# Graph-network set-up: node types as long rows, loads over three queues, gathers without bounds

## What was changed

In `set_up` the node types are loaded as 97 rows of 1024 integers; DVE casts them to floats, PE turns every eighth column in eight transposes, and DVE writes the label signs from PSUM. The loads of edges are split: SP keeps dst and its shifted copies, ACT takes src and edge_type_4, POOL edge_type_3, the weight and two short rows. The weights of the lower half of the partitions are issued by SP, of the upper half by ACT (`load_weights`, whose body is the loop of before). The indices of `src` and `dst` are limited to 99999 by a minimum on DVE. The gathers by label, of `x` and of `h` lose their bounds; the scatters keep theirs. The fills of `xg` and of every `g`, and the wait for them, go.

```diff
-        nt = sb("nt", [P, G, 8], I32)
+        groups = N // 1024
+        part = (N - groups * 1024) // 8
+        nt_rows = sb("nt_rows", [groups, 1024], I32)
+        nt_f = sb("nt_f", [groups, 1024])
+        nt = sb("nt", [P, 8], I32)
...
-        N_EDGE, N_WEIGHTS = 15, 65
+        N_EDGE, N_LATE, N_WEIGHTS = 9, 6, 65
...
+        def load_rows(eng, to, name, s):
+            eng.dma_start(to[0:full], ins[name][0:full * L].rearrange("(r j) -> r j", j=L)).then_inc(s, 16)
+
+        def load_rest(eng, to, name, s):
+            eng.dma_start(to[full:full + 1, 0:rest], ins[name][full * L:E].rearrange("(o j) -> o j", o=1)).then_inc(s, 16)
 
         @block.sync
         def _(sp):
+            dst = ins["dst"]
             sp.wait_ge(s_fill, 1)
-            dst = ins["dst"]
-            for to, name in ((raw[:, DST], "dst"), (raw[:, SRC], "src"), (raw[:, ET4], "edge_type_4"),
-                             (raw[:, ET3], "edge_type_3"), (ewf[:], "edge_weight")):
...
+            load_rows(sp, raw[:, DST], "dst", s_edges)
             sp.dma_start(raw[0:1, PREV, 1:L], dst[0:L - 1].rearrange("(o j) -> o j", o=1)).then_inc(s_edges, 16)
             sp.dma_start(raw[1:full, PREV], dst[L - 1:full * L - 1].rearrange("(r j) -> r j", j=L)).then_inc(s_edges, 16)
...
             sp.dma_start(raw[0:full, NEXT], dst[1:full * L + 1].rearrange("(r j) -> r j", j=L)).then_inc(s_edges, 16)
...
+            load_rest(sp, raw[:, DST], "dst", s_edges)
+            load_weights(sp, 0)
             sp.wait_ge(s_u8, 1)
             sp.dma_start(m.m8.rearrange("a (r j) -> r a j", j=L), u8[:]).then_inc(s_out, 16)
...
         @block.scalar
         def _(act):
             act.wait_ge(s_fill, 1)
+            load_rows(act, raw[:, SRC], "src", s_edges)
+            load_rest(act, raw[:, SRC], "src", s_edges)
+            load_rows(act, raw[:, ET4], "edge_type_4", s_edges)
+            load_rest(act, raw[:, ET4], "edge_type_4", s_edges)
             v = ins["node_type_2"]
...
-            act.dma_start(nt[:, 0:groups], v[0:groups * 1024].rearrange("(g p j) -> p g j", p=P, j=8)).then_inc(s_lab, 16)
-            act.dma_start(nt[0:part, groups], v[groups * 1024:N].rearrange("(p j) -> p j", j=8)).then_inc(s_lab, 16)
...
+            act.dma_start(nt_rows[:], v[0:groups * 1024].rearrange("(g n) -> g n", n=1024)).then_inc(s_lab, 16)
+            act.dma_start(nt[0:part], v[groups * 1024:N].rearrange("(p j) -> p j", j=8)).then_inc(s_lab, 16)
+            load_weights(act, 1)
...
+            dst = ins["dst"]
+            pool.wait_ge(s_fill, 1)
+            pool.dma_start(raw[full:full + 1, PREV, 0:rest], dst[full * L - 1:E - 1].rearrange("(o j) -> o j", o=1)).then_inc(s_late, 16)
+            pool.dma_start(raw[full:full + 1, NEXT, 0:rest - 1], dst[full * L + 1:E].rearrange("(o j) -> o j", o=1)).then_inc(s_late, 16)
+            for to, name in ((raw[:, ET3], "edge_type_3"), (ewf[:], "edge_weight")):
+                load_rows(pool, to, name, s_late)
+                load_rest(pool, to, name, s_late)
...
+            pe.wait_ge(s_nt, 1)
+            for k in range(8):
+                at = k // 4 * 512 + k % 4 * groups
+                mm = pe.transpose(pw[:, at:at + groups], nt_f[:, k::8], m.ident[0:groups, 0:groups])
+            mm.then_inc(s_nt, 1)
             pe.wait_ge(s_w, 16 * N_WEIGHTS)
+            pe.wait_ge(s_nt, 4)
...
             dve.wait_ge(s_edges, 16 * N_EDGE)
+            dve.wait_ge(s_late, 16 * N_LATE)
...
             dve.wait_ge(s_lab, 32)
-            nc.vector.tensor_scalar(m.labs[:, :, :, 1], nt[:], -2.0, 1.0, ALU.mult, ALU.add)
+            nc.vector.tensor_scalar(m.labs[:, groups, :, 1], nt[:], -2.0, 1.0, ALU.mult, ALU.add)
+            nc.vector.tensor_copy(nt_f[:], nt_rows[:]).then_inc(s_nt, 1)
...
-            nc.vector.tensor_copy(m.src_i[:], tab[:, 0])
-            nc.vector.tensor_copy(m.dst_i[:], tab[:, 1])
+            dve.wait_ge(s_nt, 2)
+            for k in range(2):
+                nc.vector.tensor_scalar(m.labs[:, 0:groups, 4 * k:4 * k + 4, 1].rearrange("p g j -> p j g"),
+                                        pw[:, 512 * k:512 * k + 4 * groups].rearrange("p (j g) -> p j g", g=groups),
+                                        -2.0, 1.0, ALU.mult, ALU.add).then_inc(s_nt, 1)
+            nc.vector.tensor_scalar(m.src_i[:], tab[:, 0], float(N - 1), None, ALU.min)
+            nc.vector.tensor_scalar(m.dst_i[:], tab[:, 1], float(N - 1), None, ALU.min)
...
-def gather_rows(nc, pool, table, idx, g, s_init, s_read, s_g, count=ROWS):
-
-    limit = pool.to_reg(count - 1)
-    pool.wait_ge(s_init, 1)
+def gather_rows(nc, pool, table, idx, g, s_read, s_g):
+
...
-                in_offset=bass.IndirectOffsetOnAxis(ap=idx[:, 8 * c + j:8 * c + j + 1], axis=0),
-                bounds_check=limit, oob_is_err=False).then_inc(s_g[c % RING], 16)
+                in_offset=bass.IndirectOffsetOnAxis(ap=idx[:, 8 * c + j:8 * c + j + 1], axis=0)).then_inc(s_g[c % RING], 16)
...
-            for t in (xa, xb, xg, g):
+            for t in (xa, xb):
                 ins_ = nc.vector.memset(t[:], 0.0)
...
-            nc.vector.memset(g[:], 0.0).then_inc(s_init, 1)
-
```

More of the change, by code:

```diff
@@ L225, in set_up @@
         s_lab = sem("su_labels")
+        s_nt = sem("su_types")
+        s_late = sem("su_edges_by_pool")
         s_out = sem("su_stored")
@@ L230, in set_up, with load_weights @@
         block = ctx.enter_context(nc.Block())
-        N_EDGE, N_WEIGHTS = 15, 65
+        N_EDGE, N_LATE, N_WEIGHTS = 9, 6, 65
+        def load_weights(eng, u):
+            rows = slice(u * D, (u + 1) * D)
+            for k in range(3):
+                eng.dma_start(raw_w[rows, HR + k, rows], ins["L1_gnn_w_hh"][k * D:(k + 1) * D]).then_inc(s_w, 16)
+                eng.dma_start(raw_w[rows, IR + k, rows], ins["L1_gnn_w_ih"][k * D:(k + 1) * D]).then_inc(s_w, 16)
+            for k in range(4):
+                eng.dma_start(raw_w[rows, WK + k, rows], ins["L1_gnn_W"][k]).then_inc(s_w, 16)
+            eng.dma_start(raw_w[rows, ATT, rows], ins["L3_gnn_W"]).then_inc(s_w, 16)
+            eng.dma_start(m.w_att[rows, rows], ins["L3_gnn_W"]).then_inc(s_w, 16)
+            for k in range(2):
+                eng.dma_start(m.w_node[rows, k, rows], ins["L2_gnn_W_node"][k]).then_inc(s_w, 16)
+            for k in range(3):
+                eng.dma_start(m.w_top[rows, k, rows], ins["L2_gnn_W_msg"][k, 0:D]).then_inc(s_w, 16)
+                eng.dma_start(m.w_bot[u * 32:(u + 1) * 32, k, rows], ins["L2_gnn_W_msg"][k, D:D + 32]).then_inc(s_w, 16)
+            col = "(d o) -> d o"
+            for k in range(3):
+                eng.dma_start(m.bias[rows, k:k + 1], ins["L1_gnn_b_hh"][k * D:(k + 1) * D].rearrange(col, o=1)).then_inc(s_w, 16)
+                to = B_TMP + k if k < 2 else B_IN
+                eng.dma_start(m.bias[rows, to:to + 1], ins["L1_gnn_b_ih"][k * D:(k + 1) * D].rearrange(col, o=1)).then_inc(s_w, 16)
+            for k in range(4):
+                eng.dma_start(m.bias[rows, B_K + k:B_K + k + 1], ins["L1_gnn_b"][k].rearrange(col, o=1)).then_inc(s_w, 16)
+            eng.dma_start(m.bias[rows, B_3:B_3 + 1], ins["L3_gnn_bias"].rearrange(col, o=1)).then_inc(s_w, 16)
@@ L1533, in _ @@
         def _(pool):
-            gather_rows(nc, pool, m.h2, m.lab_i, g, s_init, [(s_gs, 1)], s_g)
+            gather_rows(nc, pool, m.h2, m.lab_i, g, [(s_gs, 1)], s_g)
         @block.tensor
@@ L1629, in _ @@
         def _(dve):
-            nc.vector.memset(attr[:], 0.0)
-            nc.vector.memset(g[:], 0.0).then_inc(s_init, 1)
+            nc.vector.memset(attr[:], 0.0).then_inc(s_init, 1)
             def body(j, q):
@@ L1721, in _ @@
         def _(pool):
-            gather_rows(nc, pool, m.h3, m.lab_i, g, s_init, [(s_hs, 1)], s_g)
+            gather_rows(nc, pool, m.h3, m.lab_i, g, [(s_hs, 1)], s_g)
         @block.tensor
```

20 lines of the change are left out of this document (3 added, 17 removed).

## Where the time went without the edit

| | |
|---|---|
| runs | 6267.40, 6253.86, 6259.91 us; median 6259.91 |
| profiled execution | 6255.21 us, span 6253.4 us |
| mean granted clock of PE | 0.88 of full speed |
| busy of the span: PE, DVE, ACT, POOL | 66%, 68%, 45%, 67% |

### Profiler output for the unedited kernel

The page is one execution under the profiler, slowest core; times in us unless marked ns, Lnnn a source line. Parts: engine busy times, 40 slices in busy tenths (PEclk is TensorE's granted clock), DMA queues, the critical chain, the costliest instruction groups (busy, mean ns, idle before and its releaser), DMA issues. The chain is left out here.

```text
span 6253.4 us, 69919 instructions
## 1 busy us (share of the span) xinstructions
PE 4126.8 (66%) x13088; PEld 2025.5 (32%) x13088; DVE 4263.6 (68%) x6225; ACT 2817.3 (45%) x4941; POOL 4215.3 (67%) x3977
## 2 busy tenths in 40 slices
PE   0019888987777759997997899799968860102221
PEld 0004444444434334443443444344434430001110
DVE  3868888988888857776776777677746554546431
ACT  0346666677776745554554555444433321110000
POOL 2877777753434467776775777677667767774777
PEclk9999999999999979998998999999989985555555
DMA  2986555455454544443443444354445542223331
GB/s 69 297 273 208 197 171 180 157 159 164 150 165 148 160 131 123 120 123 94 123 121 100 119 120 124 105 140 135 137 107 145 148 119 71 75 71 88 103 98 55
DMA packets 701774, 843.23 MB, mean 135 GB/s; under 512 B 183377, under 2 KB 339524, under 8 KB 701646
## 3 DMA queue, kind: packets, MB, share of 16 engines
q1 hardware_dynamic: 554684, 715.49, 35.2%
q0 software_dynamic: 129360, 125.36, 10.0%
q10 hardware_dynamic: 17602, 1.05, 0.2%
HBM read 420.11 MB, written 425.30 MB: 135 GB/s over the span
## 5 line engine op out<-in xcount | busy, mean ns | idle before, releaser
L385 POOL DMA_INDIRECT step_g<-f_rows,lab_i x1568 | 1649.1, 1052 | 604.5 <-issue 476.5
L773 POOL DMA_INDIRECT nd_g<-h_and_label,src_i x392 | 429.9, 1097 | 553.9 <-ACT sgn_t L1007 445.3
L1428 DVE COPY_PREDICATED step_p_m<-step_mask,step_wb 128x512 f32<-128x512 uint8 x588 | 411.9, 701 | 330.7 <-ACT step_wb L1373 300.3
L1334 PE MATMUL step_p_w<-step_gT,wT 128*128 128x512 f32 x1176 | 609.5, 600 | 6.2 <-ACT step_wb L1373 6.2
L749 POOL DMA_INDIRECT nd_xg<-in_x,dst_i x392 | 449.2, 1146 | 235.9 <-issue 119.1
L1982 POOL DMA_INDIRECT out<-attend_o,last_i x392 | 406.4, 1037 | 177.7 <-issue 119.1
L385 POOL DMA_INDIRECT typed_g<-h_rows,lab_i x392 | 405.8, 1035 | 172.1 <-issue 119.1
L764 POOL DMA_INDIRECT h_and_label<-slot,lab_at x392 | 430.9, 1099 | 128.8 <-issue 126.0
L385 POOL DMA_INDIRECT logits_g<-h_rows,lab_i x392 | 412.7, 1053 | 153.0 <-issue 119.1
L1373 ACT ACTIVATE step_wb<-step_p_w,bias 128x512 f32<-128x512 f32 x588 | 400.5, 681 | 131.6 <-PE step_p_w L1334 131.3
L1083 DVE SCALAR_TENSOR_TENSOR nd_pre<-nd_p_n,bias,nd_rg 128x512 f32<-128x512 f32 x392 | 293.4, 748 | 176.1 <-ACT nd_rg L950 150.7
(11 more groups left out here) (275 smaller groups left out, 9941.2 us busy)
## 6 DMA issues: line engine op xcount, KB each, us to landing
f_rows<-nd_ro SPq DMA_DIRECT2D x294, 256.0 KB, 3.9
h_rows<-nd_cen SPq DMA_DIRECT2D x98, 512.0 KB, 3.8
step_mask<-masks SPq DMA_DIRECT2D x392, 128.0 KB
step_fT<-f_turned SPq DMA_DIRECT2D x196, 256.0 KB
f_turned<-step_fn SPq DMA_DIRECT2D x147, 256.0 KB, 2.1
f_rows<-step_rows SPq DMA_DIRECT2D x147, 256.0 KB
h_and_label<-nd_hx SPq DMA_DIRECT2D x49, 528.0 KB
f_rows<-nd_h SPq DMA_DIRECT2D x49, 512.0 KB, 3.0
```

The costliest lines, as they stand in the source:

```text
L385: nc.gpsimd.indirect_dma_start(out=g[:, c % RING, j, :], out_offset=None, in_=table, in_offset=bass.IndirectOffsetOnAxis(ap=idx[:, 8 * c + ...
L773: nc.gpsimd.indirect_dma_start(out=g[:, c % 2, j, :], out_offset=None, in_=m.ht, in_offset=bass.IndirectOffsetOnAxis(ap=m.src_i[:, 8 * c + ...
L1334: pe.matmul(p_w[:], lhsT=m.wT[:, WK + k, :], rhs=gT[:, h], start=True, stop=True).then_inc(s_w, 1)
L1428: nc.vector.copy_predicated(p_m[h][:], mask[:, h, k], wb[:, k - 1]).then_inc(s_sel, 1)
```

## Timing with the edit

Faster: a run takes 1.7% less time than it did.

The changed kernel took **6149.59 us** (median of 4, 6148.03 to 6164.68) against 6263.65 for the kernel before on the same chip: ratio 0.9825, 95% interval 0.9804 to 0.9846. On another chip it came at 6152.43 (5 runs) against 6259.46: 0.9829, 0.9815 to 0.9842. That is 107 to 114 us, twice the 53 of the forecast and inside its range, which takes in rival 1, a check that costs something, with its 6150 at 60 ns.

What follows compares the result with a forecast made beforehand. DVE set the node stage, PE and POOL nearly level the graph rounds, gathers typed and logits. Set-up 35, first fills 3, round fills 15, bounds nothing: 53 off 6255.2 gives 6202, plus 4.7 to the median: 6206 us; range 6115 to 6228.

Steps and rivals of the forecast that it cites:

- rival 1: Gathers: the bounds check costs something; at 60 ns, 47 us in typed and logits, 9 in three graph rounds: 6150; chance 0.3.
- its own sign: Forecast wrong if the gathers' median of 997 ns moves by over 15 ns, or the set-up ends after 95 us.
- 35 + 3 us: Set-up ends at 78 us in place of 112.75, gain 35; node stage starts 3 us earlier without two first fills.
- The five times: Set-up: edges near 43 us, labels 60, weights 72, set-up's end 78, DVE's first fill of the node stage 79.
- the guess that 20 of them go out while the node types drain: Set-up: of ACT's 34 weight issues, 20 go out by 60 us; the other 14 take 8.9 us.
- The base of the argument: Set-up: SP's and ACT's 97-row loads share one DMA engine, 8.3 us each; POOL's add nothing, 17 us if they share it.
- the second rival: Set-up: spreading loads over issuers does nothing, one engine takes 66 us, end at 93, total 6222 us; chance 0.1.
- 15 us for six rounds: Four graph rounds, typed and logits: without the fill of g, each first gather starts 2.5 us earlier.
- I take nothing: Gathers: dropping the bounds gains 0 us, judged from the gathers' median of 997 ns against the scatter's 972.
- the upper bound of 0.42 us: Gathers: most the check could cost each, from 997 ns against 578 for POOL's direct DMA, which reads no index.
- ACT's waits for gathers in typed and logits moving by eight times the difference: Typed and logits: sign that, with the gathers' median against 997 ns, decides whether the check has a cost.
- The cap: First three graph rounds: a gain from dropping bounds is at most some 3 us each, from PE's 2.5 us waiting for gathers.

Runs made afterwards that it cites:

- Run 1: The changed kernel with the bounds put back on every gather (by label, of x, of h); 6219.39 us, ratio 0.9945 to the kernel before.
- run 2: The kernel before with the changed set-up alone, its bounds, fills and waits for them kept; 6230.86 us, ratio 0.9959.
- run 10: The changed kernel with the messages of the last stage kept in PSUM instead of SBUF; 6135.38 us, ratio 0.9804, last stage 523.0 us.

## Review

### Why the prediction was right and wrong

By its own sign the forecast is wrong: the gathers' median moved by 53 ns, and the prediction allowed 15. The time is in the range because rival 1 was let into it.

**Set-up, right.** Forecast 35 + 3 us, measured 37.9. The five times that it names came within 1.5 us. In between, ACT's weights started at 46.25 in place of 43, and the guess that 20 of them go out while the node types drain held; their being there at 72 owes something to luck. The base of the argument, one engine for all 97-row loads of SP and ACT and other engines for POOL's, was tested from both sides: with POOL's rows on SP the set-up ends at 92.96, with 96 rows at 41.45. The reason given for POOL, that a load on one engine leaves fifteen idle, is not what the trace shows: its loads had over three engines busy (20.8% of sixteen).

The Trainium skill, "DMA: Bandwidth & Descriptors", section "Why a DMA increments its semaphore by 16 and not by 1", gives the number of engines as the largest up to 16 that divides the rows. The trace agrees for SP and ACT: 97 rows moved at 25 GB/s, 96 rows at 207 with all loads of the set-up. It also has an exception for some direct copies issued by GpSimd. POOL's 97 rows agree with that. The rule of the same page that issuers are not separate queues was weighed as the second rival. It holds for SP and ACT, whose two queues share one engine (3.3% of sixteen each). What it concludes, that another issuer saves issue time alone, does not hold for POOL's loads here: the change of issuer was worth 14.6 us.

**Fills, nearly.** 15 us for six rounds took the first gather to stand beside SP's first issue. It stands 0.66 us behind it (2244.90 and 2245.56), so a round saves 1.9, not 2.5, some 11 in all; the first fills gave 3.3 for 3. Run 1 against run 2 has 11.5 for both, against the 18 of the forecast.

**Bounds, wrong.** The step that failed is "I take nothing: a scatter that skips and a gather that does not differ by 25 ns". That row pair compares skipping with not skipping, and both instructions carry the bound; it could not show the price of the bound. Run 1 skips nothing and has 997, so it is not the skipping. The term is 53 ns, an eighth of the upper bound of 0.42 us. The two rows were far from the question, and the value at one end was chosen for nearness alone.

**Rival 1, right in the sum and wrong in the parts.** It priced typed and logits alike, 784 gathers in full. At 53 ns that is 42 us, and 40 came; but logits gave 38 and typed 2. That the sum came out is luck: typed lost to collisions what logits won from them. "ACT's waits for gathers in typed and logits moving by eight times the difference" missed in both: 0.42 us a chunk expected, 0.07 measured in typed and 0.8 in logits. What was missing is the second price of a gather, the time it waits for DVE, which the trace of before already showed in the distance between the median (997) and the maximum (1462) of the earlier trace rows.

**Graph rounds, under-sized.** A gain of at most 3 us a round was allowed for bounds. In the ten profiles without bounds in these rounds the first three take 1669.4 to 1673.9 us together, in run 1, with bounds and without fills, 1686.0: 12 to 17 us, 4 to 5.5 a round. The cap came from one stretch of the second round; over all three rounds, their starts included, PE waits for gathers 89 us in the first profile of before, 150 in run 1 and 53 in the second profile of the changed kernel, but for DVE's carry 108, 57 and 146. The two waits trade, and neither by itself gives the price; which one does stays open. The fourth round, read as paced by PE alone, moved by 4 us while POOL lost 41 there, as the reading has it.

**Last stage, not explained.** The change does not touch it, yet without run 10's edit it took 539.6 to 541.2 us in every profile with the new set-up, against 536.1 and 538.0 before. No run shows why.

### What to carry to other kernels

Read an instruction that sets the pace by its whole distribution: the median gives its price, the tail says what it meets, and a cut of 53 ns moved the second as much as the first. When two stages issue the same instructions and a change pays in one only, look at what the other engine is doing at the moment each of them starts, then move one operand to test it. And a load's count of rows is a parameter of its own: one row less was worth 37 us of the set-up, as much as the whole change of the set-up (34), and another issuer for two of the 97-row loads 15.
